# A graph-attention layer on one core: four of sixteen column tiles take their mask from a scaled copy turned round by transfers

## The chip, the core and the metric

One core of one Trainium2 chip. The metric is device time in microseconds (us) of one launch; the profile names the engines PE (TensorE), DVE (VectorE), ACT (ScalarE), POOL (GpSimd) and SP (SyncE).

## What is computed

```python
# x: 8192 x 128 f32, adj: 8192 x 8192 int32 of 0 and 1, a: 256 x 1 f32
h = max(layernorm(x), 0)
t = logmap0(h)                                  # arctanh(|h|) h / |h| by rows
e = leaky_relu(t @ a[:128] + (t @ a[128:]).T, 0.2)
p = softmax(where(adj > 0, e, -9e15), axis=1)
return x + proj(expmap0(p @ t))
```

The score of row i and column j is a leaky relu of a sum of two vectors, so no matrix of scores is ever multiplied out; the matrix work is p @ t, 8192 x 8192 x 129 (the last column of the right side holds ones and gives the softmax's denominator).

## The kernel before, in words

The output rows are worked off in 16 blocks (`NB`) of 512 rows (`BLK` = `R` x 128, R = 4). In each block the 8192 columns are walked in 64 tiles of 128 (`ST`); a tile is one step g, g = 64 b + j. Sixteen tiles are a quarter of 2048 columns (`QW`, `NQ` = 4 quarters in a block). A step holds columns on partitions and the 512 rows along the free axis, so the mask, which lies row by row in memory, has to be turned round for it.

- Entries: GpSimd issues a casting transfer (int32 to bf16) for each item, an item being 128 rows x 2048 columns, into one of four slots of `adj_sb` (`load`). Once loaded, VectorE makes the mask `min(adj, 1)` of two items at a time into the ring `s_sb` (`make_mask`, L611), which holds six quarters (`QRING`). For block 0 ScalarE does that by a sign (L392). A slot of `adj_sb` is free once its mask is made.
- Row maxima: over each item, VectorE takes the largest product of mask and a bf16 row vector (`row_max`, L600). From the four quarters' maxima follows the row offset of the next block (`row_stats`), and from it `diag`, four 128 x 128 diagonal matrices (L657).
- Mask step: TensorE multiplies the mask tile with `diag` into one of five PSUM banks `mb` (`mask_step`, L855, four matmuls of 128 columns a step). This turns the tile round and scales it by the row's offset.
- Of 16 steps, the seven at `D_OF_16` go by VectorE: `t_sb = max(a8row, nb8) + mb` (`step`, L665), then ScalarE takes the exponential (L418). For the other nine ScalarE puts a relu of the score into the bank first (`score`, L405), TensorE adds the mask onto it, and ScalarE takes the exponential from the bank.
- Product: TensorE multiplies `p_sb` with `v` in f32 (`product_step`, L869), eight matmul records a step, into three PSUM banks in turn.

The order on TensorE is written out by hand: for two steps at a time the masks of g+3 and g+4, then the products of g-1 and g. VectorE's order is `dve_block`: after each of seven steps in a quarter (slots 0 to 6) comes a row maximum (slots 0, 2, 4, 6) or a mask of two items (slots 1, 5), for the block that follows; in quarter 3 the row statistics come in slots 3 to 5, and the small work that ends the block before is spread over quarters 0 to 2. `t_sb` has three buffers, `p_sb` four. GpSimd's order is: loads, and between them the products that end the block before (`empties` L331 and L334, `weighted`, `root`, `finish`). SP issues the stores, the loads of `x` and of the score rows.

Of the kernel before, what the change touches and what calls it, by code (L numbers as in the profile page):

```python
# [5 lines left out]
ALU = mybir.AluOpType  # L6
# [7 lines left out]
P = 128  # L14


def gat_kernel(nc: bass.Bass, x: bass.AP, adj: bass.AP, att: bass.AP, out: bass.AP,
# [38 lines left out]

    QRING = 6
    D_OF_16 = (0, 2, 4, 6, 9, 11, 13)
# [8 lines left out]
    with ExitStack() as ctx:  # L67
# [58 lines left out]
        mu_ps = mb[BANKS - 1][:, 0:DV]  # L126
# [5 lines left out]
        adj_in = [sem(f"adj_in{r}") for r in range(R)]  # L132
# [74 lines left out]

        def d_upto(g):

            return g // 16 * len(D_OF_16) + sum(k < g % 16 for k in D_OF_16)  # L210

        def d_at(d):

            return d // len(D_OF_16) * 16 + D_OF_16[d % len(D_OF_16)]

        def a_upto(g):

            return g - d_upto(g)

        def wait_used(engine, quarter):  # L220

            if quarter >= QRING:
                engine.wait_ge(masked, d_upto((quarter - QRING + 1) * SQ))
                engine.wait_ge(summed, a_upto((quarter - QRING + 1) * SQ))

        def wait_mask(engine, item):

            if item < NQ * R:
                engine.wait_ge(signs_act, item + 1)
            else:  # L230
                engine.wait_ge(signs, (item - NQ * R) // 2 + 1)


        @block.sync
        def _(sp):
# [12 lines left out]
            def scores(b):  # L248

                if b != 1:  # L250
                    sp.wait_ge(t_ok, d_upto((b - 1) * ST))
# [14 lines left out]

            scores(1)
            load_x(0)
            scores(2)
            for b in range(3, NB):  # L270
                store(b - 3)
                load_x(b - 2)
                scores(b)
            for b in range(NB - 3, NB - 1):
                store(b)
                load_x(b + 1)
# [9 lines left out]
        def _(pool):  # L286
# [29 lines left out]
            def load(first, n):  # L316

                for item in range(first, min(first + n, NB * NQ * R)):
                    b, k, r = item // (NQ * R), item // R % NQ, item % R
                    if item >= R:  # L320
                        wait_mask(pool, item - R)
                    G.dma_start(adj_sb[:, r * QW:(r + 1) * QW],  # L322
                                adj[b * BLK + r * P:b * BLK + (r + 1) * P, k * QW:(k + 1) * QW]
                                ).then_inc(adj_in[r], 16)
# [41 lines left out]
            load(0, 12)  # L366
            pool.wait_ge(mx_ok, 1)
            G.partition_all_reduce(mxg[:, 0:3], mx[:, 0:3], P, RMAX).then_inc(mxg_ok, 1)
            load(12, 12)
            for b in range(NB):  # L370


                item = (b + 1) * NQ * R
                load(item + 8, 2)
                if b > 0:
                    empties(b)
                    weighted(b)
                load(item + 10, 4)
                if b > 0:
                    root(b)  # L380
                load(item + 14, 4)
                if b > 0:
                    finish(b)
                load(item + 18, 6)
# [3 lines left out]
        def _(act):  # L388
            def sign(item):
                r = item % R  # L390
                act.wait_ge(adj_in[r], 16 * (item // R + 1))
                nc.scalar.activation(mask_at(item // R, r), adj_sb[:, r * QW:(r + 1) * QW], ACT.Sign  # L392
                                     ).then_inc(signs_act, 1)

            def score(g):

                b, j = g // ST, g % ST
                act.wait_ge(a8_in[b % 2], b // 2 * 16 + 16)
                if g < BANKS:
                    act.wait_ge(bits_ok, 1)  # L400
                elif is_d(g - BANKS):
                    act.wait_ge(t_ok, d_upto(g - BANKS + 1))
                else:
                    act.wait_ge(exp_ok, g - BANKS + 1)
                nc.scalar.activation(mb[g % BANKS][:, :], a8row[:, b % 2 * BLK:b % 2 * BLK + BLK], ACT.Relu,  # L405
                                     bias=rbias[:, j:j + 1]).then_inc(score_ok, 1)

            def exp_step(g):
                j = g % ST
                if is_d(g):  # L410
                    act.wait_ge(t_ok, d_upto(g + 1))
                    source, offset = t_sb[:, d_upto(g) % 3, :], bias[:, j:j + 1]
                else:
                    act.wait_ge(summed, a_upto(g + 1))
                    source, offset = mb[g % BANKS][:, :], pbias[:, j:j + 1]
# [19 lines left out]
            def act_block(b):  # L435
                for j in range(ST):
# [6 lines left out]
                    if g + AHEAD < NB * ST and not is_d(g + AHEAD):  # L443
                        score(g + AHEAD)
# [43 lines left out]
            for g in range(AHEAD):  # L488
                if not is_d(g):
                    score(g)  # L490
# [6 lines left out]
        def _(dve):  # L497
# [105 lines left out]
            def make_mask(item):  # L603
# [3 lines left out]
                r = item % R  # L607
                for k in range(2):
                    dve.wait_ge(adj_in[r + k], 16 * (item // R + 1))
                wait_used(dve, item // R)  # L610
                V.tensor_scalar(mask_at(item // R, r, 2), adj_sb[:, r * QW:(r + 2) * QW], 1.0, None, ALU.min  # L611
                                ).then_inc(signs, 1)
# [47 lines left out]
            def step(g):  # L660
                b, j, d = g // ST, g % ST, d_upto(g)
                dve.wait_ge(masked, d + 1)
                if d >= 3:
                    dve.wait_ge(exp_ok, d_at(d - 3) + 1)
                V.scalar_tensor_tensor(t_sb[:, d % 3, :], a8row[:, b % 2 * BLK:b % 2 * BLK + BLK], nb8[:, j:j + 1],  # L665
                                       mb[g % BANKS][:, :], ALU.max, ALU.add).then_inc(t_ok, 1)
# [31 lines left out]

            def dve_block(b):


                finish = b > 0
                dve.wait_ge(a8_in[b % 2], b // 2 * 16 + 16)
                for k in range(NQ):
                    for slot in range(len(D_OF_16)):
                        step(b * ST + k * SQ + D_OF_16[slot])
                        item = (b + 1) * (NQ * R) + 4 * k + 2
                        if finish and (k, slot) == (0, 4):
                            fin_den(b)
                        if finish and (k, slot) == (1, 0):  # L710
                            fin_squares(b)
                        if finish and (k, slot) in ((1, 1), (1, 2)):
                            fin_seed(b, slot - 1)
                        if finish and (k, slot) == (2, 1):
                            fin_norm(b)
                        if finish and (k, slot) == (2, 4):
                            fin_gain(b)
                        if b + 1 < NB and (k, slot) == (3, 3):
                            row_stats(b + 1, 0)
                            row_stats(b + 1, 1)  # L720
                        if b + 1 < NB and (k, slot) == (3, 4):
                            row_stats(b + 1, 2)
                        if b + 1 < NB and (k, slot) == (3, 5):
                            row_stats(b + 1, 3)
                        if slot in (0, 2, 4, 6):
                            next_max(item + slot // 2)
                        if slot in (1, 5):
                            make_mask(item + 2 if slot == 1 else item + 4)
                        if b == 0 and slot == 3 and k < 2:
                            next_max(NQ * R + k)  # L730

# [12 lines left out]
            for item in (NQ * R, NQ * R + 2):  # L744
                make_mask(item)
# [45 lines left out]
        def _(pe):  # L791
# [35 lines left out]
            for bank in mb[0:BANKS - 1]:  # L827
                for r in range(R):
                    last = T.matmul(bank[:, r * P:(r + 1) * P], identb[:, :], identb[:, :],
# [11 lines left out]
            def mask_step(g):  # L841

                b, j = g // ST, g % ST
                if j == 0:
                    pe.wait_ge(diag_ok, b + 1)
                if g == BANKS - 1:
                    pe.wait_ge(mu_out, 1)
                if not is_d(g):
                    pe.wait_ge(score_ok, a_upto(g + 1))
                elif g >= BANKS and is_d(g - BANKS):  # L850
                    pe.wait_ge(t_ok, d_upto(g - BANKS + 1))
                elif g >= BANKS:
                    pe.wait_ge(exp_ok, g - BANKS + 1)
                for r in range(R):
                    last = T.matmul(mb[g % BANKS][:, r * P:(r + 1) * P],  # L855
                                    mask_at(g // SQ, r)[:, j % SQ * P:(j % SQ + 1) * P],
# [4 lines left out]
            def product_step(g, pairs=(0, 1)):  # L861
                b, j = g // ST, g % ST
                pe.wait_ge(exp_ok, g + 1)
                for pair in pairs:
                    if j == 0 and b > 0:
                        pe.wait_ge(acc_out, 2 * b - 2 + pair)
                    for r in (2 * pair, 2 * pair + 1):
                        c = bank_of(b, pair) + r % 2 * DV
                        last = T.matmul(acc[:, c:c + DV], p_sb[:, g % 4, r * P:(r + 1) * P], v[:, j, :],  # L869
# [42 lines left out]
```

## Time and profile before

| | |
|---|---|
| median of 3 runs | 1307.52 us (1306.26 to 1307.91) |
| profiled execution, whole time | 1307.17 us |
| its span | 1305.4 us |
| busy PE / DVE / ACT / POOL | 1249.7 / 1108.3 / 1101.8 / 427.3 us |
| share of the 16 DMA engines, casting loads / SP's transfers | 56.1% / 5.1% |

The first 100 us prepare vectors and the masks of block 0; then come 16 blocks, 73.48 us each once the pattern repeats, and some 10 us of ending. A row of the timeline gives start, duration, engine, line, operation, output and inputs; in brackets stands how long the engine idled just before it and what released it. Durations of operations that follow one another overlap a little, so a cost on an engine is best read from start to start.

### The profile page before, as it was taken

How to read it: one execution, taken by the hardware profiler on the slowest of the kernel's cores; microseconds unless marked ns; L12 is line 12 of the kernel's file. 1: busy time of each engine (PE TensorE's matmuls, PEld its weight loads, DVE VectorE, ACT ScalarE, POOL GpSimd, SP SyncE). 2: the span in 40 equal slices, each digit the busy share in tenths (PEclk: the TensorE clock that was granted, in tenths of full speed). 3: DMA queues.
4: the chain of work that ended last, by engine and by line, in shares of the span. 5: the costliest groups of instructions: out<-in, count | busy, mean ns of one | idle time of the engine just before them, and what ended most of it. 6: DMA issues, size and time to landing. Idle time of an engine off the chain costs nothing.

```text
span 1305.4 us, 32145 instructions
## 1 busy us (share of the span) xinstructions
PE 1249.7 (96%) x12689; PEld 1234.5 (95%) x12689; DVE 1108.3 (85%) x1582; ACT 1101.8 (84%) x1802; POOL 427.3 (33%) x569
## 2 busy tenths in 40 slices
PE   6767997999999999999999999999999999999997
PEld 6667997999999999999999999999999999999996
DVE  7698977899989999899989999899989999899323
ACT  7895886888888888888888888888888888888885
POOL 1101105253342425253342425253342425243110
PEclk9997998999999999999999999999999999999998
DMA  9566574676658666676658666676658666672000
GB/s 231 109 137 130 105 131 81 131 132 122 128 107 154 115 130 120 132 130 122 128 108 154 113 131 119 133 129 123 126 111 154 112 130 120 134 128 60 2 17 9
DMA packets 64919, 153.10 MB, mean 117 GB/s; under 512 B 5312, under 2 KB 29952, under 8 KB 64768
## 3 DMA queue, kind: packets, MB, share of 16 engines
q0 software_dynamic: 36864, 134.23, 56.1%
q1 hardware_dynamic: 27904, 16.81, 5.1%
q8 instruction: 99, 1.62, 0.5%
q14 instruction: 52, 0.43, 0.1%
HBM read 281.02 MB, written 4.23 MB: 219 GB/s over the span
## 4 chain that ended last, share of the span: by engine, by line
PE 88%; issue 4%; ACT 3%; DVE 2%; DMA 2%; POOL 0%; SPq 0%; DVEq 0%; ACTq 0%; POOLq 0%
PE acc L869 70%; PE mb L855 17%; ACT s_sb L392 1%; DMA adj_sb<-in_adj_dram 1%; ACT mb L405 1%; DMA v<-in_x_dram 1%; ACT v L455 0%; ACT s_sb L463 0%; SPq L237 0%; DVE junk L600 0%; DVE p_sb L600 0%; POOL adj_sb L322 0%; DVE s_sb L611 0%; DVE v L595 0%; DVE t_sb L665 0%
## 5 line engine op out<-in xcount | busy, mean ns | idle before, releaser
L869 PE MATMUL acc<-v,p_sb 128*128 128x129 f32 x8192 | 1030.8, 279 | 0.8 <-ACT p_sb L418 0.8
L869 PEld LDWEIGHTS acc<-v,p_sb 128*128 128x128 f32 x8192 | 959.9, 193 | 1.1 <-ACT p_sb L418 1.1
L600 DVE CUSTOM_DVE_ANT_0 junk<-s_sb,brow 128x2048 bf16<-128x2048 bf16 x248 | 574.7, 2317 | 0.0
L665 DVE SCALAR_TENSOR_TENSOR t_sb<-a8row,nb,mb 128x512 f32<-128x512 f32 x448 | 331.9, 741 | 156.8 <-PE mb L855 155.9
L418 ACT ACTIVATE p_sb<-mb,pbias 128x512 f32<-128x512 f32 x576 | 386.4, 678 | 67.1 <-PE acc L869 62.1
L418 ACT ACTIVATE p_sb<-t_sb,bias 128x512 f32<-128x512 f32 x448 | 321.9, 719 | 106.5 <-DVE t_sb L665 86.8
L405 ACT ACTIVATE mb<-a8row,rbias 128x512 f32<-128x512 f32 x576 | 392.0, 681 | 0.0
L322 POOL DMA_DIRECT2D adj_sb<-in_adj_dram x256 | 138.6, 545 | 641.9 <-DVE s_sb L611 583.9
L855 PE MATMUL mb<-diag,s_sb 128*128 128x128 bf16 x4096 | 316.8, 220 | 17.2 <-ACT mb L405 9.8
L855 PEld LDWEIGHTS mb<-diag,s_sb 128*128 128x128 bf16 x4096 | 273.7, 98 | 27.0 <-ACT mb L405 14.0
L611 DVE TENSOR_SCALAR s_sb<-adj_sb 128x4096 bf16<-128x4096 bf16 x120 | 150.9, 1258 | 3.4 <-DMA adj_sb<-in_adj_dram 3.4
L361 POOL TENSOR_TENSOR ob<-vb,fs 128x512 f32<-128x512 f32 x15 | 43.3, 2884 | 103.4 <-DVE fs L696 103.4
L339 POOL TENSOR_TENSOR vb<-acc_sb,fs 128x512 f32<-128x512 f32 x15 | 43.1, 2870 | 18.4 <-DVE fs L670 18.4
L331 POOL TENSOR_TENSOR fm<-musum,flag 128x516 f32<-128x516 f32 x15 | 35.4, 2363 | 10.9 <-issue 10.8
L809 PEld LDWEIGHTS acc<-avec,s_sb 128*128 128x128 f32 x128 | 28.9, 331 | 7.6 <-ACT s_sb L463 7.6
L352 POOL TENSOR_TENSOR fs<-con,fs 128x4 f32<-128x4 f32 x45 | 33.9, 753 | 3.5
L392 ACT ACTIVATE s_sb<-adj_sb 128x2048 bf16<-128x2048 bf16 x16 | 30.6, 1915 | 3.9 <-DMA adj_sb<-in_adj_dram 3.8
L809 PE MATMUL acc<-avec,s_sb 128*128 128x2 f32 x128 | 28.6, 345 | 5.0 <-ACT s_sb L463 5.0
L363 POOL TENSOR_TENSOR ob<-ob,xb 128x512 f32<-128x512 f32 x15 | 31.2, 2080 | 1.2
L342 POOL TENSOR_TENSOR sq<-vb 128x512 f32<-128x512 f32 x15 | 27.7, 1844 | 1.2
L803 PE MATMUL mb<-ident,v 128*128 128x128 f32 x64 | 17.3, 430 | 10.9 <-ACT v L455 10.9
L334 POOL TENSOR_TENSOR acc_sb<-acc_sb,fm 128x516 f32<-128x516 f32 x15 | 19.2, 1282 | 24.0 <-ACT acc_sb L428 22.9
(121 smaller groups left out, 332.2 us busy)
## 6 DMA issues: line engine op xcount, KB each, us to landing
adj_sb<-in_adj_dram POOLq DMA_DIRECT2D x256, 512.0 KB, 6.9
v<-in_x_dram SPq DMA_DIRECT2D x8, 512.0 KB, 7.3
a8row<-a_rows_dram SPq DMA_DIRECT2D x16, 256.0 KB, 7.1
xb<-in_x_dram SPq DMA_DIRECT2D x16, 256.0 KB, 9.7
out_dram<-ob SPq DMA_DIRECT2D x15, 256.0 KB, 5.7
out_dram<-ob SPq DMA_DIRECT2D x2, 128.0 KB, 1.9
avec<-in_att_dram SPq DMA_DIRECT2D x2, 0.5 KB, 3.6
a_rows_dram<-tr_a SPq DMA_DIRECT2D x1, 32.0 KB, 6.5
```

Source lines behind the costliest of these rows:

```text
L322: G.dma_start(adj_sb[:, r * QW:(r + 1) * QW], adj[b * BLK + r * P:b * BLK + (r + 1) * P, k * QW:(k + 1) * QW]).then_inc(adj_in[r], 16)
L339: G.tensor_tensor(vb[:, :, :], acc_sb[:, :, 0:D], over_rows(fs[:, 0, :], D), ALU.mult).then_inc(vb_ok, 1)
L361: chain(G.tensor_tensor(ob[:, :, :], vb[:, :, :], over_rows(fs[:, 10, :], D), ALU.mult))
L392: nc.scalar.activation(mask_at(item // R, r), adj_sb[:, r * QW:(r + 1) * QW], ACT.Sign).then_inc(signs_act, 1)
L405: nc.scalar.activation(mb[g % BANKS][:, :], a8row[:, b % 2 * BLK:b % 2 * BLK + BLK], ACT.Relu, bias=rbias[:, j:j + 1]).then_inc(score_ok, 1)
L418: nc.scalar.activation(p_sb[:, g % 4, :], source, ACT.Exp, bias=offset).then_inc(exp_ok, 1)
L600: V.tensor_tensor_reduce(product, mask_at(item // R, r), brow[:, k * QW:(k + 1) * QW], 1.0, -1.0, ALU.mult, ALU.max, pm[:, r, k:k + 1]).th ...
L611: V.tensor_scalar(mask_at(item // R, r, 2), adj_sb[:, r * QW:(r + 2) * QW], 1.0, None, ALU.min).then_inc(signs, 1)
L665: V.scalar_tensor_tensor(t_sb[:, d % 3, :], a8row[:, b % 2 * BLK:b % 2 * BLK + BLK], nb8[:, j:j + 1], mb[g % BANKS][:, :], ALU.max, ALU.ad ...
L809: last = T.matmul(ab_ps[:, t, :], u_t[:, t * P:(t + 1) * P], avec[:, :], start=True, stop=True)
L855: last = T.matmul(mb[g % BANKS][:, r * P:(r + 1) * P], mask_at(g // SQ, r)[:, j % SQ * P:(j % SQ + 1) * P], diag[:, b % 2 * BLK + r * P:b ...
L869: last = T.matmul(acc[:, c:c + DV], p_sb[:, g % 4, r * P:(r + 1) * P], v[:, j, :], start=(j == 0 and r % 2 == 0), stop=True, skip_group_ch ...
```

## The change

The columns of four of the seven VectorE steps (`T_OF_16`) no longer go through TensorE. Those four tiles are, by a renaming of columns within the quarter (`tile_of`, `col_of`), the last 512 columns of it. For each quarter VectorE multiplies them by the row offset into `sc` (`scale`, four operations of 128 x 512 bf16), SP issues one transposing transfer from `sc` into one of two buffers `mt`, and `step` adds from `mt` where it added from the bank. The other twelve tiles of 16 keep the mask step. `scale` of the next quarter stands in slot 3, of the next block's first quarter in slot 5, behind `row_stats`.

The casting transfers write straight into the ring, `make_mask` and ScalarE's sign work in place, `adj_sb` is gone. A load of a quarter (four items in a row) waits until the ring's slot has been used up by TensorE and by `scale`. The transposes stand in SP's queue between its other transfers. GpSimd does one small product of constants before the blocks begin. The sum of `v` for empty rows moves from the last bank `mb` to `acc`.

```diff
+    D_OF_16 = (0, 2, 4)
+    T_OF_16 = (6, 9, 11, 13)
+    V_OF_16 = D_OF_16 + T_OF_16
...
-        adj_sb = sb("adj_sb", [P, R * QW], BF16)
+        sc = sb("sc", [P, R * TC * P], BF16)
+        mt = sb("mt", [P, 2, R * TC, P], BF16)
...
+            def transpose(q):
+                sp.wait_ge(scaled, q + 1)
+                if q >= 2:
+                    sp.wait_ge(t_ok, v_upto((q - 1) * SQ))
+                sp.dma_start_transpose(mt[:, q % 2, :, :], sc[:, :]).then_inc(mt_in[q % 2], 16)
...
+            transpose(0)
+            for b in range(NB):
+                transpose(b * NQ + 1)
+                if 0 < b < NB - 1:
+                    scores(b + 1)
+                transpose(b * NQ + 2)
+                transpose(b * NQ + 3)
+                if b > 0:
+                    store(b - 1)
+                    load_x(b)
+                if b + 1 < NB:
+                    transpose(b * NQ + 4)
...
+            def load(q):
+                if q >= QRING:
+                    pool.wait_ge(masked, d_upto((q - QRING + 1) * SQ))
+                    pool.wait_ge(summed, a_upto((q - QRING + 1) * SQ))
+                    pool.wait_ge(scaled, q - QRING + 1)
+                for r in range(R):
+                    G.dma_start(mask_at(q, r), adj[...]).then_inc(adj_in[(q * R + r) % (QRING * R)], 16)
...
+            for q in range(NQ):
+                load(q)
             pool.wait_ge(mx_ok, 1)
             G.partition_all_reduce(mxg[:, 0:3], mx[:, 0:3], P, RMAX).then_inc(mxg_ok, 1)
+            pool.wait_ge(ab_ok, 1)
+            for q in range(NQ, QRING):
+                load(q)
+            chain(G.tensor_tensor(fs[:, 1, :], con[:, C_HALF, :], con[:, C_HALF, :], ALU.mult))
             for b in range(NB):
                 if b > 0:
+                    load(b * NQ + 5)
                     empties(b)
                     weighted(b)
+                load(b * NQ + 6)
                 if b > 0:
                     root(b)
+                load(b * NQ + 7)
                 if b > 0:
                     finish(b)
+                load(b * NQ + 8)
...
+            def scale(q):
+                if q > 0:
+                    dve.wait_ge(mt_in[(q - 1) % 2], 16 * ((q - 1) // 2 + 1))
+                for r in range(R):
+                    last = V.tensor_scalar(sc[:, r * TC * P:(r + 1) * TC * P], mask_at(q, r)[:, MC:QW],
+                                           rs[:, 4, r:r + 1], None, ALU.mult)
+                last.then_inc(scaled, 1)
...
             def step(g):
+                if is_d(g):
+                    dve.wait_ge(masked, d_upto(g) + 1)
+                    offsets = bank(g)[:, :]
+                else:
+                    q, c = g // SQ, T_OF_16.index(g % 16)
+                    dve.wait_ge(mt_in[q % 2], 16 * (q // 2 + 1))
+                    offsets = mt[:, q % 2, :, :].rearrange("p (r c) k -> p r c k", c=TC)[:, :, c, :]
...
-            for item in (NQ * R, NQ * R + 2):
-                make_mask(item)
+            scale(0)
...
             def mask_step(g):
+                if is_t(g):
+                    return
```

## Rows read from the trace of the kernel before

**Rows 1.** The page: busy time by engine, and the chain that ended last.
```profile
PE 1249.7 (96%) x12689; PEld 1234.5 (95%) x12689; DVE 1108.3 (85%) x1582; ACT 1101.8 (84%) x1802; POOL 427.3 (33%) x569
...
PE 88%; issue 4%; ACT 3%; DVE 2%; DMA 2%; POOL 0%; SPq 0%; DVEq 0%; ACTq 0%; POOLq 0%
```

**Rows 2.** Busy time by engine in one whole block of the repeating pattern.
```profile
600.00:673.48 73.48, 73.37 (x770) 72.80 (x769) 66.53 (x85) 63.84 (x105) 28.38 (x37) 1.00 0.67 127
```

**Rows 3.** Timeline: TensorE over one pair of steps, and VectorE back to back.
```profile
606.88 0.61 PE L855 MATMUL mb<-diag,s_sb 128*128 128x128 bf16 x8
607.33 2.00 PE L869 MATMUL acc<-v,p_sb 128*128 128x129 f32 x16
609.17 0.61 PE L855 MATMUL mb<-diag,s_sb 128*128 128x128 bf16 x8
...
667.66 0.75 DVE L665 SCALAR_TENSOR_TENSOR t_sb<-a8row,nb,mb 128x512 f32<-128x512 f32 x1
668.32 2.29 DVE L600 CUSTOM_DVE_ANT_0 junk<-s_sb,brow 128x2048 bf16<-128x2048 bf16 x1
670.53 0.74 DVE L665 SCALAR_TENSOR_TENSOR t_sb<-a8row,nb,mb 128x512 f32<-128x512 f32 x1
```

**Rows 4.** VectorE's groups from 276 to 1188 us: busy, mean ns | idle before.
```profile
L600 DVE CUSTOM_DVE_ANT_0 junk<-s_sb,brow 128x2048 bf16<-128x2048 bf16 x200 | 463.9, 2320 | 0.0
L665 DVE SCALAR_TENSOR_TENSOR t_sb<-a8row,nb,mb 128x512 f32<-128x512 f32 x348 | 257.6, 740 | 84.3 <-PE mb L855 83.4
L611 DVE TENSOR_SCALAR s_sb<-adj_sb 128x4096 bf16<-128x4096 bf16 x100 | 126.1, 1261 | 0.0
```

**Rows 5.** Timeline of `diag` and a mask; two lines' durations (ns, min/median/max).
```profile
176.97 0.74 DVE L657 TENSOR_SCALAR diag<-identb,rs 128x128 bf16<-128x128 bf16 x4
177.62 1.22 DVE L611 TENSOR_SCALAR s_sb<-adj_sb 128x4096 bf16<-128x4096 bf16 x1
...
L784 DVE SCALAR_TENSOR_TENSOR ob<-vb,fs,xb x4: 346/347/352, 1302.0 to 1302.7; 128x128 f32<-128x128 f32 x4
...
L760 DVE SCALAR_TENSOR_TENSOR acc_sb<-musum,flag,acc x4: 344/344/350, 1295.4 to 1296.2; 128x129 f32<-128x129 f32 x4
```

**Rows 6.** Timeline from 609 to 613 us: VectorE beside GpSimd.
```profile
609.02 2.14 POOL L363 TENSOR_TENSOR ob<-ob,xb 128x512 f32<-128x512 f32 x1
610.60 2.70 DVE L600 CUSTOM_DVE_ANT_0 junk<-s_sb,brow 128x2048 bf16<-128x2048 bf16 x1
```

**Rows 7.** Transfers of that block by queue; adjacency loads, and landing of `xb` (min/median/max).
```profile
q0 software_dynamic: 2304, 8.39, 62.5%
q1 hardware_dynamic: 1200, 0.79, 4.4%
...
adj_sb<-in_adj_dram POOLq DMA_DIRECT2D x256, 512.0 KB, 6.9
...
DMA to landing us min/median/max: 3.1/9.7/15.0
```

**Rows 8.** Timeline around GpSimd's first product of the block loop.
```profile
195.82 0.61 PE L855 MATMUL mb<-diag,s_sb 128*128 128x128 bf16 x8
198.50 1.04 POOL L331 TENSOR_TENSOR fm<-musum,flag 128x516 f32<-128x516 f32 x1 [10.78 <-issue]
205.39 1.03 PE L855 MATMUL mb<-diag,s_sb 128*128 128x128 bf16 x8 [7.12 <-ACT mb L405]
209.74 0.61 PE L855 MATMUL mb<-diag,s_sb 128*128 128x128 bf16 x8
```

**Rows 9.** The start of block 0: timeline, and busy time and clock from 100 us.
```profile
101.77 2.35 DVE L611 TENSOR_SCALAR s_sb<-adj_sb 128x4096 bf16<-128x4096 bf16 x2
104.24 0.73 DVE L665 SCALAR_TENSOR_TENSOR t_sb<-a8row,nb,mb 128x512 f32<-128x512 f32 x1
111.27 1.23 DVE L611 TENSOR_SCALAR s_sb<-adj_sb 128x4096 bf16<-128x4096 bf16 x1 [3.43 <-DMA adj_sb<-in_adj_dram]
...
100.00:128.00 28.00, 22.03 (x183) 21.03 (x184) 24.14 (x35) 16.09 (x26) 4.68 (x8) 0.76 0.71 134
```

More of the change, by code:

```diff
@@ L131, in gat_kernel @@
         a_in = sem("a_in")
-        adj_in = [sem(f"adj_in{r}") for r in range(R)]
+        adj_in = [sem(f"adj_in{i}") for i in range(QRING * R)]
+        scaled = sem("scaled")
+        mt_in = [sem(f"mt_in{i}") for i in range(2)]
         consts = sem("consts")
@@ L206, in is_d, with is_t, is_v, tile_of @@
             return g % 16 in D_OF_16
-        def d_upto(g):
-            return g // 16 * len(D_OF_16) + sum(k < g % 16 for k in D_OF_16)
-        def d_at(d):
-            return d // len(D_OF_16) * 16 + D_OF_16[d % len(D_OF_16)]
-        def a_upto(g):
[L218 to L224, printed above, removed]
+        def is_t(g):
+            return g % 16 in T_OF_16
+        def is_v(g):
+            return g % 16 in V_OF_16
+        def tile_of(g):
+            k = g % 16
+            if is_t(g):
+                return SQ - TC + T_OF_16.index(k)
+            return k - sum(t < k for t in T_OF_16)
+        def col_of(g):
+            return g % ST // SQ * SQ + tile_of(g)
+        def upto(g, steps):
+            return g // 16 * len(steps) + sum(k < g % 16 for k in steps)
+        def d_upto(g):
+            return upto(g, D_OF_16)
+        def v_upto(g):
+            return upto(g, V_OF_16)
+        def v_at(n):
+            return n // len(V_OF_16) * 16 + V_OF_16[n % len(V_OF_16)]
+        def a_upto(g):
+            return g - v_upto(g)
+        def m_upto(g):
+            return g - upto(g, T_OF_16)
+        def bank(g):
+            return mb[m_upto(g) % BANKS]
+        def bank_before(g):
+            n = m_upto(g) - BANKS
+            per = 16 - TC
+            return n // per * 16 + [k for k in range(16) if k not in T_OF_16][n % per]
         def wait_mask(engine, item):
@@ L231, in wait_mask, with wait_entries @@
                 engine.wait_ge(signs, (item - NQ * R) // 2 + 1)
+        def wait_entries(engine, item):
+            q = item // R
+            engine.wait_ge(adj_in[item % (QRING * R)], 16 * (q // QRING + 1))
         @block.sync
@@ L314, in over_tiles @@
                 return square.unsqueeze(1).broadcast_to([P, R, square.shape[-1]])
[L316 to L324, printed above, removed]
+            def load(q):
+                if q >= NB * NQ:
+                    return
+                b, k = q // NQ, q % NQ
+                if q >= QRING:
[3 more added lines that the diff above has]
+                for r in range(R):
+                    G.dma_start(mask_at(q, r), adj[b * BLK + r * P:b * BLK + (r + 1) * P, k * QW:(k + 1) * QW]
+                                ).then_inc(adj_in[(q * R + r) % (QRING * R)], 16)
             def empties(done):
@@ L442, in act_block @@
                         save_acc(b - 1, SAVE_AT.index(j))
-                    if g + AHEAD < NB * ST and not is_d(g + AHEAD):
+                    if g + AHEAD < NB * ST and not is_v(g + AHEAD):
                         score(g + AHEAD)
@@ L488, in _ @@
             for g in range(AHEAD):
-                if not is_d(g):
+                if not is_v(g):
                     score(g)
@@ L703, in dve_block @@
                 dve.wait_ge(a8_in[b % 2], b // 2 * 16 + 16)
                 for k in range(NQ):
[L705 to L718, printed above, removed]
+                    item = (b + 1) * (NQ * R) + R * k
@@ new lines, in dve_block @@
+                    for slot in range(len(V_OF_16)):
+                        step(b * ST + k * SQ + V_OF_16[slot])
+                        if b > 0:
+                            finish(b, k, slot)
+                        if slot == 0:
+                            if (b, k) != (0, 0):
+                                next_max(item + 1)
+                            else:
+                                make_mask(item)
+                        if slot == 1:
+                            make_mask(item + 2)
+                        if slot == 2:
+                            next_max(item + 2)
+                        if slot == 3 and k < NQ - 1:
+                            scale(b * NQ + k + 1)
+                            if b == 0 and k < 2:
+                                next_max(NQ * R + k)
+                        if slot == (4 if k < NQ - 1 else 3):
+                            next_max(item + 3)
+                        if slot == 4 and k == NQ - 1 and b + 1 < NB:
@@ L729, in dve_block @@
-                        if b == 0 and slot == 3 and k < 2:
-                            next_max(NQ * R + k)
+                        if slot == 5:
+                            if k == NQ - 1 and b + 1 < NB:
+                                row_stats(b + 1, 2)
+                                row_stats(b + 1, 3)
+                                scale(b * NQ + k + 1)
+                            make_mask(item + 4)
+                        if slot == 6:
+                            next_max(item + 4)
@@ L825, in _ @@
             pe.wait_ge(brow_sb, NT // 4)
-            for bank in mb[0:BANKS - 1]:
+            for full in mb:
                 for r in range(R):
-                    last = T.matmul(bank[:, r * P:(r + 1) * P], identb[:, :], identb[:, :],
+                    last = T.matmul(full[:, r * P:(r + 1) * P], identb[:, :], identb[:, :],
                                     start=(r == 0), stop=True, skip_group_check=True)
```

122 lines of the change are left out of this document (57 added, 65 removed).

## The prediction

> **What bounds the kernel now.** I read the page first: TensorE is busy for 96% of the span and carries 88% of the chain that ended last, and VectorE and ScalarE follow at 85% and 84% [rows 1]. Shares over the span hide stages, so next comes one block of the repeating pattern, 73.48 us long [rows 2]. There TensorE is busy for all but 0.1 us at full clock, VectorE for 66.53 us, ScalarE for 63.84 us. So in the blocks TensorE sets the pace, and VectorE has 6.95 us to spare. Its idle time bears that out: 83.4 of the 84.3 us that it waits over 912 us of blocks are waits for a mask bank from TensorE [rows 4]. Two places lie outside the pattern: block 0, with a clock of 0.76 and a wait on a transfer [rows 9], and GpSimd's first product [rows 8].
>
> **TensorE's masks.** A pair of steps takes 609.17 - 606.88 = 2.29 us, of which the two masks take 607.33 - 606.88 = 0.45 us [rows 3], 0.225 us a step. A block loses 16 mask steps: 16 x 0.225 = 3.6 us, and TensorE would need 73.48 - 3.6 = 69.9 us. This lies wholly on the path, until another engine is later.
>
> **VectorE's additions.** `scale` adds 16 operations of 128 x 512 a block. No such operation is in the trace; its nearest rows are `diag`, the same operation with a row's scalar on 128 columns, and the mask on 4096 [rows 5]. Four `diag` cost 177.62 - 176.97 = 0.65 us start to start, 0.163 each, the last lasting 0.25. From 0.25 us at 128 columns to 1.22 at 4096 a column costs 0.97 / 3968 = 0.244 ns, so 384 more cost 0.094 us and one `scale` operation 0.257 us. That is 1.03 us a quarter, 4.1 us a block. The far bound is `diag`'s whole cost per column, 4 x 0.163 = 0.65 us an operation, 10.4 us a block; below 0.163 each (2.6 us a block) it can't go. I take the line between the rows, because both are this operation on bf16.
>
> The four changed steps read the offset from SBUF and not from PSUM. The same operation with two SBUF inputs takes 346 ns (L784), with one in PSUM 344 ns (L760) [rows 5], so I take them at today's 0.66 us start to start [rows 3], no gain and no loss.
>
> They now have two SBUF inputs, as the row maximum has. One row maximum that starts under a GpSimd product lasts 2.70 us and not the 2.29 of an undisturbed one [rows 3, 6]; on the mean it is 2.320, 0.03 over it, or 1.3% [rows 4]. The mask's mean is 1.261 against 1.22, 3%. On 16 x 0.66 us of steps and 4.1 us of `scale` that is 0.15 + 0.15 = 0.3 us a block. The Trainium skill, SBUF — State Buffer, "Who interferes with whom", says that such an instruction and a GpSimd instruction that reads SBUF exclude each other for the whole of it; its sum is the fourth rival.
>
> So VectorE needs 66.5 + 4.1 + 0.3 = 70.9 us a block, 1 us more than TensorE, and becomes the bound. ScalarE's work is the same, 63.8 us, and fits. Waits for masks mostly go: only slots 0 to 2 still wait for TensorE, and its masks run three to four steps ahead (3 x 1.1 us). I add 0.1 us for what is left: 71.0 us, a saving of 2.5 us in each of blocks 1 to 14, 35 us in all. In the last block VectorE has no masks or maxima to make, so TensorE sets the pace and 3.6 us go.
>
> **The transposes.** A quarter's transfer (512 KB) is issued by SP after slot 3 (step 6) and must have landed by step 6 of the next quarter: 16 x 1.1 us less the step and `scale`, about 15.7 us. For a block's first quarter it is issued at slot 5 behind `row_stats`: about 10 us. No transpose is in the trace. The nearest rows: an adjacency load of equal size lands after 6.9 us; `xb`, 256 KB in 512 packets, after 3.1 to 15.0, median 9.7 [rows 7]. I take 7 to 10 us, hidden, by the load of equal size. If it is made of 256-byte rows it has 2048 packets, four times `xb`'s, and the far end is 3.1 + 4 x (9.7 - 3.1) = 29.5 us, hidden no more; below it is hidden too, so a faster one gains nothing. The Trainium skill (Advanced Engine Details and Errata, "X-Bar Transpose (TRN2)") puts transposes at 350 to 400 GB/s, an estimate of 1.5 us each; the sum would be the same, and no row here shows it.
>
> A wait is added on SP: behind a transpose stand the next score rows (needed a block later, 60 us of cover), the store and the load of `xb`. The transpose of the next block's first quarter stands behind the store, which waits for GpSimd's last two products. They start from slot 4 of quarter 2 and the second takes 2.14 us [rows 6]; at 3 us for the first, an estimate from its width, they are done some 15 us ahead of slot 5 of quarter 3. If that cover is gone, VectorE waits.
>
> **Loads into the ring.** The four loads of a quarter now start together when TensorE has used up the slot, about 12 us ahead of the first in-place mask (slot 5) and 20 ahead of the second. Casting loads take 62.5% of the engines' time, 0.625 x 18.4 = 11.5 us a quarter [rows 2, 7], so the first two land after some 8 us, all after 14: hidden by 4 us. GpSimd's products stand between the loads as before; each group of them ends before its quarter does.
>
> **GpSimd's first product.** Today it is preceded by 10.78 us in which GpSimd waits for nothing that the profile shows. Behind it VectorE, ScalarE and TensorE stop: from 195.82 to 205.39 one pair takes 9.57 us and not 2.29, and the next, to 209.74, 4.35 [rows 8]: 7.3 + 2.1 = 9.3 us on the path. In the change a product runs at about 65 us, with nothing due from GpSimd until quarter 0 is used up (about 120 us). All 9.3 us go.
>
> **Block 0.** Two masks (2.35 us) ahead of it give way to one `scale` (1.0), and the 3.43 us wait on a load goes, since block 1's first loads are issued long before [rows 9]. Its first transposed step may wait about 1 us for the first transfer. With VectorE's usual pace after that I take 5 us less for the start and block 0 together.
>
> **Sum.** Against the profiled execution's 1307.17 us (0.35 below the median): 35 + 3.6 + 9.3 + 5 = 53 us. Forecast 1255 us.
>
> **The rivals.**
> 1. TensorE stays the bound, since VectorE's costs overlap better: 15 x 1.1 us more, 1239 us. For it: `diag`'s lower bound. Against it: the 4.1 us by rows.
> 2. The block-first transposes come late. Where one lands L us after its issue, VectorE stops for L - 10 once a block. At L = 12.5 that is 2.5 x 15 = 38 us: 1293 us. For it: `xb`'s 15.0.
> 3. Transposes in small packets that take turns with the loads' (slower). A load packet takes 0.625 x 16 x 73.48 / 2304 = 0.319 us of an engine, one of SP's 0.044 x 16 x 73.48 / 1200 = 0.043 [rows 2, 7]. With 128 packets an engine, the block-first transpose sends some 48 in the 2 us before the next quarter's 36 load packets come; 36 more take turns (36 x 0.362 = 13.0), the last 44 take 1.9: 17 us and 2 to complete, 9 late. 15 x 9 = 135 us: about 1390 us. It decides from L = 13.5, where 3.5 us a block eat the 53 us saved. The DMA engines' share would be 62.5 + 4.4 + 128 x 0.043 / 18.4 = 97%, so hardly any slack. Against it: what the nearest row in bytes shows.
> 4. GpSimd and VectorE exclude each other. GpSimd's own work without its 16 loads of 0.53 us is about 20 us of a block [rows 2], so about 9 of the 32 new operations would start under a product of some 2 us and wait 1 us on the mean: 9 us a block, 1255 + 126 = 1381 us. Against it: the longest stretch of a row maximum, 0.4 us. By that page's rule the trace agrees only that they disturb each other.
> 5. The early product doesn't take the 10.78 us with it, because something else causes them: 1264 us.
>
> **How the numbers follow.** Chances: forecast (1245 to 1268) 0.46; rival 1 0.08; rival 2 0.13; rival 3 0.22; rival 4 or `scale` at its far bound 0.05; rival 5 0.06. Anything under 1304.9 is faster by over 0.2%, about what a measurement here can tell from no change. All but rivals 3 and 4 are faster, less 0.02 of rival 2: 0.71; same 0.03; slower 0.26. The range goes from 1237 (rival 1) to 1340: it takes in rivals 2 and 5 and the milder half of late transposes; what is left out is the severe form and the far bounds, under 0.2.
>
> **What would show it.** A step each: TensorE's L855 group a quarter smaller (3072 matmuls), blocks of 71 us with VectorE over 98% busy and TensorE's waits pointing at ScalarE and VectorE; `scale` at 0.34 us an operation; no VectorE wait on `mt`'s transfer, landing under 10 us; no idle time of 10 us on GpSimd after 180 us; the first L665 near 103. It is wrong if L665 or the scale line waits on a transfer in every block, or if the DMA share nears 1.

## The result, and the profile after

| | before | after |
|---|---|---|
| median | 1307.42 us (14 runs) | 1310.07 us (14 runs) |
| ratio, 95% interval | | 1.0021 [1.0013, 1.003] |
| span of the profiled execution | 1305.4 us | 1308.3 us |
| one block of the repeating pattern | 73.48 us | 75.10 us |

The change makes the kernel 0.2% slower, 2.65 us, where 53 us less were forecast. The page of the changed kernel, busy time by engine and the chain that ended last, answers to [rows 1]:

```profile
PE 1201.4 (92%) x11669; PEld 1175.1 (90%) x11669; DVE 1234.9 (94%) x1838; ACT 1084.3 (83%) x1802; POOL 495.6 (38%) x570
...
PE 64%; DVE 17%; issue 11%; ACT 5%; DMA 1%; SPq 0%; DVEq 0%; ACTq 0%; POOL 0%; POOLq 0%
```

TensorE lost 48 us of work as meant. VectorE gained 127 us, and 17% of the chain now runs on it, where it was 2%. One block of the pattern shows it more plainly than the page; the columns are stretch, length, busy PE, PEld, DVE, ACT, POOL, clock, DMA share and GB/s, to be held against [rows 2]:

```profile
600.00:675.10 75.10, 70.60 (x707) 69.27 (x706) 74.93 (x101) 62.81 (x104) 32.81 (x37) 1.00 0.79 152
```

VectorE is busy for all but 0.2 us: it is the bound, as forecast. But it needs 74.9 us for its block and not 70.9. Its groups show where the 4 us lie, read over the same 912 us of blocks as [rows 4]; mean duration in ns, then idle time:

```profile
L660 DVE CUSTOM_DVE_ANT_0 junk<-s_sb,brow 128x2048 bf16<-128x2048 bf16 x195 | 455.9, 2338 | 0.0
L742 DVE SCALAR_TENSOR_TENSOR t_sb<-a8row,nb,mt 128x512 f32<-128x512 f32 x196 | 175.8, 897 | 0.0
L670 DVE TENSOR_SCALAR s_sb<-s_sb 128x4096 bf16<-128x4096 bf16 x97 | 140.9, 1452 | 0.0
L742 DVE SCALAR_TENSOR_TENSOR t_sb<-a8row,nb,mb 128x512 f32<-128x512 f32 x144 | 105.9, 736 | 0.0
L679 DVE TENSOR_SCALAR sc<-s_sb,rs 128x512 bf16<-128x512 bf16 x196 | 55.3, 341 | 0.0
```

The same line, L742, has two rows: the step on PSUM means 736 ns, the step on a turned tile 897. The mask went from 1261 to 1452 ns. `scale` has the 0.34 us that were worked out. No row waits for anything: the time is inside the operations. The timeline of VectorE and GpSimd shows what it is:

```profile
625.57 3.26 DVE L660 CUSTOM_DVE_ANT_0 junk<-s_sb,brow 128x2048 bf16<-128x2048 bf16 x1
625.58 1.10 POOL L388 TENSOR_TENSOR fm<-musum,flag 128x516 f32<-128x516 f32 x1
...
631.22 2.28 DVE L660 CUSTOM_DVE_ANT_0 junk<-s_sb,brow 128x2048 bf16<-128x2048 bf16 x1
631.52 3.11 POOL L391 TENSOR_TENSOR acc_sb<-acc_sb,fm 128x516 f32<-128x516 f32 x1 [4.85 <-ACT acc_sb L488]
633.43 1.75 DVE L742 SCALAR_TENSOR_TENSOR t_sb<-a8row,nb,mt 128x512 f32<-128x512 f32 x1
...
640.14 1.37 POOL L399 TENSOR_TENSOR sq<-vb 128x512 f32<-128x512 f32 x1
640.53 2.06 DVE L670 TENSOR_SCALAR s_sb<-s_sb 128x4096 bf16<-128x4096 bf16 x1
```

GpSimd's product L391 starts while a row maximum runs, and lasts 3.11 us; in a stretch in which VectorE stood still (in the kernel without the early product, below) the same product took 1.27. It ends at 634.63. The turned step that begins at 633.43 has 1.20 us of it left and lasts 1.01 us longer than the 0.74 us of an undisturbed one. The mask at 640.53 has 0.98 us of L399 left and lasts 0.85 longer. I went through every turned step, row maximum and mask between 276 and 1188 us: 72 are stretched, about six a block. Of these, 61 begin under a product of GpSimd, ten (row maxima, as at 625.57) 0.01 us ahead of one, and one 0.3 us ahead. The stretch is what is left of the product, less 0.1 to 0.2 us. Together they are 64.7 us, 5.3 us a block. In the kernel before the same count is 12.0 us, 0.97 a block. That difference, 4.3 us a block, accounts for the miss: 65.6 (VectorE's 66.53 us of a block before, less the 0.97) + 4.1 (`scale`) + 5.3 = 75.0 us, against 75.1 measured.

The Trainium skill (SBUF — State Buffer, "Who interferes with whom") says just that: a VectorE instruction with two SBUF inputs, or in a two-port fast mode, and a GpSimd instruction that reads SBUF take turns, each for its whole length. The trace agrees, with the stretches above. A step on PSUM is not held up: in the kernel before, 62 of them begin under a product with over 0.4 us left, and none lasts longer than 0.75 us.

### The profile page after: what moved, and what is told of

Its sections match the earlier page's. It is cut to its first block, busy times and chain, and to the rows that moved or that the text cites. A ratio compares the mean times of both kernels' runs of the same rounds, so it can differ in the third digit from the quotient of the medians.

```text
span 1308.3 us, 30481 instructions
## 1 busy us (share of the span) xinstructions
PE 1201.4 (92%) x11669; PEld 1175.1 (90%) x11669; DVE 1234.9 (94%) x1838; ACT 1084.3 (83%) x1802; POOL 495.6 (38%) x570
## 3 DMA queue, kind: packets, MB, share of 16 engines
q1 hardware_dynamic: 161024, 50.38, 20.3%
## 4 chain that ended last, share of the span: by engine, by line
PE 64%; DVE 17%; issue 11%; ACT 5%; DMA 1%; SPq 0%; DVEq 0%; ACTq 0%; POOL 0%; POOLq 0%
PE acc L965 53%; PE mb L950 11%; DVE junk L660 9%; DVE t_sb L742 4%; ACT mb L465 2%; DVE s_sb L670 2%; ACT s_sb L453 1%; DMA s_sb<-in_adj_dram 1%; DMA v<-in_x_dram 1%; ACT v L515 0%; DVE sc L679 0%; DVE pm L660 0%; ACT acc_sb L488 0%; ACT s_sb L523 0%; SPq L280 0%
## 5 line engine op out<-in xcount | busy, mean ns | idle before, releaser
L950 PE MATMUL mb<-diag,s_sb 128*128 128x128 bf16 x3072 | 260.6, 220 | 54.9 <-ACT mb L465 46.2
L380 POOL DMA_DIRECT2D s_sb<-in_adj_dram x256 | 139.0, 565 | 378.6 <-PE mb L950 358.6
L950 PEld LDWEIGHTS mb<-diag,s_sb 128*128 128x128 bf16 x3072 | 212.3, 98 | 73.9 <-ACT mb L465 58.1
L742 DVE SCALAR_TENSOR_TENSOR t_sb<-a8row,nb,mt 128x512 f32<-128x512 f32 x256 | 227.1, 888 | 3.1 <-ACT p_sb L478 3.0
L742 DVE SCALAR_TENSOR_TENSOR t_sb<-a8row,nb,mb 128x512 f32<-128x512 f32 x192 | 141.5, 737 | 34.0 <-PE mb L950 34.0
L670 DVE TENSOR_SCALAR s_sb<-s_sb 128x4096 bf16<-128x4096 bf16 x120 | 172.9, 1441 | 0.0
L391 POOL TENSOR_TENSOR acc_sb<-acc_sb,fm 128x516 f32<-128x516 f32 x15 | 45.0, 2997 | 90.8 <-ACT acc_sb L488 90.8
L679 DVE TENSOR_SCALAR sc<-s_sb,rs 128x512 bf16<-128x512 bf16 x256 | 73.3, 346 | 0.0
L405 POOL TENSOR_TENSOR fs<-fs,con 128x4 f32<-128x4 f32 x15 | 31.0, 2067 | 89.2 <-DVE fs L759 89.2
L409 POOL TENSOR_TENSOR fs<-con,fs 128x4 f32<-128x4 f32 x45 | 62.8, 1396 | 3.5
L453 ACT ACTIVATE s_sb<-s_sb 128x2048 bf16<-128x2048 bf16 x16 | 30.8, 1926 | 0.5 <-DMA s_sb<-in_adj_dram 0.5
```

The costliest lines, as they stand in the source:

```text
L380: G.dma_start(mask_at(q, r), adj[b * BLK + r * P:b * BLK + (r + 1) * P, k * QW:(k + 1) * QW]).then_inc(adj_in[(q * R + r) % (QRING * R)], 16)
L391: G.tensor_tensor(acc_sb[:, :, :], acc_sb[:, :, :], fm[:, :, :], ALU.add).then_inc(acc_ok, 1)
L409: chain(G.tensor_tensor(w, con[:, C_3HALF, :], w, ALU.subtract))
L670: V.tensor_scalar(of, of, 1.0, None, ALU.min).then_inc(signs, 1)
L679: last = V.tensor_scalar(sc[:, r * TC * P:(r + 1) * TC * P], mask_at(q, r)[:, MC:QW], rs[:, 4, r:r + 1], None, ALU.mult)
L742: V.scalar_tensor_tensor(t, scores, nb8[:, j:j + 1], offsets, ALU.max, ALU.add).then_inc(t_ok, 1)
```

## The experiments

Theory 1 is that GpSimd's products hold VectorE up. The main rival is that the new operations, or the transposing transfers beside them, are dearer by themselves. Each run was timed against the kernel before on the same chip, whose medians were 1307.0 to 1307.3 us. Groups of VectorE below are from 276 to 1150 us.

**GpSimd's wide products narrowed.**

```diff
-chain(G.tensor_tensor(ob[:, :, :], vb[:, :, :], over_rows(fs[:, 10, :], D), ALU.mult))
+chain(G.tensor_tensor(ob[:, :, 0:1], vb[:, :, 0:1], over_rows(fs[:, 10, :], 1), ALU.mult))
   # and the other five wide products of the block's end likewise
```

> The changed kernel with GpSimd's wide products of the block's end (L388, L391, L396, L399, L418, L420 of the changed kernel) cut from 512 or 516 columns to 4, so the output leaves out most of these products. Theory 1 (a VectorE operation with two SBUF inputs, or in the fast mode, stands until the GpSimd product that runs ends): in the trace of the changed kernel these waits are 5.3 us a block over the undisturbed durations; with the wide products gone at most 1 us a block stays, the block goes from 75.1 to about 70.5 us, and the whole to 1310 - 14 x 4.6 = about 1245 us. The step on turned tiles then means 0.75 us or less, the mask 1.25 or less. Rival (the new operations or the transposing transfers slow VectorE themselves, with or without GpSimd): no change within 4 us, 1306 to 1312, and the step on turned tiles still means 0.9.

Measured: 1236.64 us, ratio 0.9463 [0.9449, 0.9477]. A block takes 69.82 us. Its VectorE groups, and busy time in a stretch as long as a block before:

```profile
L662 DVE CUSTOM_DVE_ANT_0 junk<-s_sb,brow 128x2048 bf16<-128x2048 bf16 x200 | 455.8, 2279 | 0.0
L744 DVE SCALAR_TENSOR_TENSOR t_sb<-a8row,nb,mt 128x512 f32<-128x512 f32 x201 | 149.1, 742 | 0.0
L672 DVE TENSOR_SCALAR s_sb<-s_sb 128x4096 bf16<-128x4096 bf16 x100 | 121.9, 1219 | 0.0
```

```profile
600.00:673.48 73.48, 73.46 (x744) 72.84 (x744) 73.20 (x110) 66.81 (x109) 29.74 (x37) 1.00 0.89 166
```

All three operations fall to their undisturbed durations (the turned step to 742 ns, as the step on PSUM), with the same transposes, loads and scaling in place. The rival falls. TensorE and VectorE are now both busy nearly all the time: without the collisions the change is worth 3.66 us a block, the 3.6 us of TensorE's masks, and VectorE fits beside TensorE, where the forecast had it 1 us behind. As this kernel leaves out most of GpSimd's products, its time is no goal that the change could reach.

**Two of those products done twice.**

```diff
+chain(G.tensor_tensor(sq[:, :, :], vb[:, :, :], vb[:, :, :], ALU.mult))
 G.tensor_tensor(sq[:, :, :], vb[:, :, :], vb[:, :, :], ALU.mult).then_inc(sq_ok, 1)
   # and the product L418 likewise
```

> The changed kernel with two of GpSimd's wide products (L399 and L418) done twice each. Theory 1: VectorE is the bound and each further product meets one VectorE operation for 0.8 to 1.1 us: 1.6 to 2.2 us a block more, about 1310 + 14 x 1.9 = 1337 us. Rival: GpSimd has over half of its time free, and its longer work is hidden: 1310 us within 3.

Measured: 1331.59 us, ratio 1.019 [1.0173, 1.0207]; 76.65 us a block, 1.55 more. GpSimd is busy for 41% of the span, so its own time isn't short. The rival falls: the dose acts through VectorE, whose stretches go from 5.3 to 7.0 us a block:

```profile
L744 DVE SCALAR_TENSOR_TENSOR t_sb<-a8row,nb,mt 128x512 f32<-128x512 f32 x184 | 186.1, 1011 | 0.0
```

**Two turned tiles in place of four.**

```diff
-D_OF_16 = (0, 2, 4);  T_OF_16 = (6, 9, 11, 13)
+D_OF_16 = (0, 2, 4, 9, 13);  T_OF_16 = (6, 11)
```

> The changed kernel with two turned tiles in a quarter (steps 6 and 11) and not four; the steps 9 and 13 go by TensorE and PSUM again. TensorE then needs 73.48 - 8 x 0.225 = 71.7 us a block, VectorE 65.6 undisturbed + 16 x 0.19 of scale = 68.7 us. Theory 1 (GpSimd's products cost VectorE what its operations with two SBUF inputs or in the fast mode meet; steps on PSUM give them room): waits of 2 to 3.5 us a block, so 71.7 to 72.2 us a block and 1310 - 14 x 3.1 = about 1267 us (1260 to 1275). Rival (the waits don't depend on how many steps read SBUF): 68.7 + 5.3 = 74.0 us a block, 1295 us.

Measured: 1331.0 us, ratio 1.0183 [1.0166, 1.0199]; 76.66 us a block. Both expectations missed:

```profile
L742 DVE SCALAR_TENSOR_TENSOR t_sb<-a8row,nb,mb 128x512 f32<-128x512 f32 x228 | 168.6, 740 | 22.7 <-PE mb L950 22.7
...
L742 DVE SCALAR_TENSOR_TENSOR t_sb<-a8row,nb,mt 128x512 f32<-128x512 f32 x92 | 97.5, 1059 | 0.0
```

The stretches are 5.8 us a block, no less than with four tiles: three turned steps a block are stretched, as many as before, on half as many steps. Steps 6 and 11 are slots 3 and 5, right behind the row maxima under which GpSimd's products start. And VectorE now also waits 2.0 us a block for masks from TensorE (22.7 us over 11.4 blocks), perhaps because the tiles that needed no mask were its slack; that is argued, not shown. Taking away two turned steps that met no product changed nothing in the stretches; whether the place is what counts, the next run asks.

**Four turned tiles in other slots.**

```diff
-D_OF_16 = (0, 2, 4);  T_OF_16 = (6, 9, 11, 13)
+D_OF_16 = (0, 6, 11);  T_OF_16 = (2, 4, 9, 13)
```

> The changed kernel with the same number of turned tiles, four in sixteen, but the steps on PSUM put elsewhere: steps 0, 6, 11 by TensorE and 2, 4, 9, 13 turned (slots 1, 2, 4, 6), where the change has 0, 2, 4 and 6, 9, 11, 13. With two turned tiles at steps 6 and 11 the waits were as large (5.8 us a block) as with four, so it is the place that counts. Theory 1: slots 3 and 5 are where GpSimd's products L391, L396 and L418 hold VectorE; a step on PSUM runs beside them for 0.66 us. Waits of about 2.3 us a block (0.4 behind L391, 0.2 to 0.4 for the others, 0.98 for L388) instead of 5.3: 72.0 us a block, 1310 - 14 x 3.1 = 1267 us (1258 to 1275). Rival (what counts is how many VectorE operations read two SBUF inputs, wherever they stand): 1310 us within 4.

Measured: 1295.14 us, ratio 0.9909 [0.9894, 0.9924]; 73.69 us a block.

```profile
L742 DVE SCALAR_TENSOR_TENSOR t_sb<-a8row,nb,mt 128x512 f32<-128x512 f32 x190 | 161.5, 850 | 0.0
L670 DVE TENSOR_SCALAR s_sb<-s_sb 128x4096 bf16<-128x4096 bf16 x95 | 117.4, 1236 | 0.0
L742 DVE SCALAR_TENSOR_TENSOR t_sb<-a8row,nb,mb 128x512 f32<-128x512 f32 x142 | 105.0, 740 | 11.3 <-PE mb L950 10.9
```

The rival (1310 us) falls: the same operations in the same number, in other places, take 1.4 us a block less. So the place counts, and not the number alone. The stretches fall from 5.3 to 2.8 us a block (0.3 of it on `scale`), near the 2.3 expected; the mask is almost free of them. The time was still missed by 28 us: 0.9 us a block is a new wait for masks, and products that no longer met the mask met the turned step behind it. Block 0 also takes 75.64 us in place of 71.85; 2.39 us of that is a wait for the first transpose, which is now needed earlier.

**Two wide products on ScalarE.**

```diff
-G.tensor_tensor(vb[:, :, :], acc_sb[:, :, 0:D], over_rows(fs[:, 0, :], D), ALU.mult)
+nc.scalar.activation(vb[:, r, :], acc_sb[:, r, 0:D], ACT.Copy, scale=fs[:, 0, r:r + 1])   # r = 0 to 3, after step 12
   # and the product L418 likewise, after step 44
```

> The changed kernel with two of GpSimd's wide products (L396 and L418, both a row's factor times 512 columns) made by ScalarE, four operations of 128 columns each, after steps 12 and 44 of the block. Theory 1: the two VectorE operations that wait 0.78 us each for them don't any more, perhaps also those behind; ScalarE's 2.4 us more are hidden in its 11 us of idle time: 1.6 to 2.4 us a block less, 1310 - 14 x 2 = about 1282 us (1276 to 1288). Rival (the wait moves to the next product, or ScalarE's operations come on the path): 1305 us or more.

Measured: 1279.28 us, ratio 0.9785 [0.9768, 0.9802]; 72.98 us a block, 2.1 less, as expected. ScalarE's work is hidden:

```profile
600.00:672.98 72.98, 70.20 (x707) 69.25 (x706) 72.44 (x101) 65.08 (x113) 26.46 (x34) 1.00 0.83 156
```

**Both together.**

> The same other places for the turned tiles, together with the two wide products on ScalarE (that kernel alone took 1279 us, 72.98 us a block, with 1.0 us of waits a block on turned steps and 1.7 on row maxima). Theory 1: the 1.0 us goes to under 0.3: 72.2 us a block, about 1268 us, hardly better than the other places alone, as both take the same waits away. Rival (the gains add up): 1245 us or less.

Measured: 1278.82 us, ratio 0.9783 [0.9767, 0.9799]; 72.56 us a block. VectorE's steps, here from 276 to 1188 us:

```profile
L755 DVE SCALAR_TENSOR_TENSOR t_sb<-a8row,nb,mt 128x512 f32<-128x512 f32 x202 | 150.7, 746 | 0.0
L755 DVE SCALAR_TENSOR_TENSOR t_sb<-a8row,nb,mb 128x512 f32<-128x512 f32 x151 | 111.8, 741 | 12.4 <-PE mb L963 11.7 <-ACT p_sb L473 0.3
```

The stretches of the turned step are gone, as expected, but VectorE waits 1.0 us a block for masks in their place. The rival falls, as the gains don't add up, and the 1268 us expected were missed by 11. Against ScalarE's products alone a block is 0.42 us shorter, but block 0 takes 75.65 us and not 71.86, so the two kernels can't be told apart by their times. They are the fastest of the study that compute the whole, 2.2% below the kernel before.

**The early product alone**, in the kernel before.

```diff
             load(12, 12)
+            chain(G.tensor_tensor(fs[:, 1, :], con[:, C_HALF, :], con[:, C_HALF, :], ALU.mult))
             for b in range(NB):
```

> The kernel before with one line of the change alone: GpSimd's small product of constants after its first loads. If the 10.78 us ahead of the first product go with it, the 9.3 us on the path go: 1298 us. If they come again at the first wide product: 1307 us.

Measured: 1297.79 us, ratio 0.993 [0.9915, 0.9945]: 9.4 us, against 9.3 worked out. One line of the change, alone, gains 0.7%.

**The changed kernel without the early product.**

> The changed kernel without the early product. The 11 us come again at the first wide product. VectorE is the bound there and stands for some 4 us until the product is made, as in the kernel with the ring alone, or longer: 1314 to 1319 us. Rival (loads far enough ahead hide it all): 1310 us.

Measured: 1314.67 us, 4.6 us more than with it. The timeline of GpSimd and of VectorE:

```profile
187.49 1.04 POOL L388 TENSOR_TENSOR fm<-musum,flag 128x516 f32<-128x516 f32 x1 [11.40 <-issue]
188.61 1.27 POOL L391 TENSOR_TENSOR acc_sb<-acc_sb,fm 128x516 f32<-128x516 f32 x1
...
189.92 0.18 DVE L745 RECIPROCAL fs<-acc_sb 128x4 f32<-128x4 f32 x1 [5.23 <-POOL acc_sb L391]
```

The 11 us come again, as expected, and VectorE stands 5.23 us. The rest is hidden, as with the ring alone (next).

**The ring alone**, without turned tiles and early product.

```diff
-T_OF_16 = (6, 9, 11, 13)
+T_OF_16 = ()                 # D_OF_16 = (0, 2, 4, 6, 9, 11, 13); no scale, no transpose, no early product
```

> The changed kernel with the turned tiles taken back (all seven steps of VectorE through TensorE again, no scale, no transposes) and without the early product: what is left of the change is the loads into the ring, masks in place, and five ready banks. Theory 1: TensorE is the bound as before at 73.5 us a block; only the start of block 0 gains, 3 to 5 us: 1303 us. Rival (loads of four items in a burst, or masks in place, cost VectorE or GpSimd something on the path): 1308 us or more, with blocks over 73.6 us.

Measured: 1296.63 us, ratio 0.9924 [0.991, 0.9939], 6 us better than expected. The blocks take 73.55 us, so loads in a row of four and masks in place cost 0.07 us a block, 1 us in all. More than the start was gained. The first product comes as late as ever, but the block in which it stands takes 77.78 us and not 82.55, from VectorE's first step to its next first step: 4.2 us over the pattern and not 9.1. The largest part of this is one pair on TensorE:

```profile
188.99 0.61 PE L937 MATMUL mb<-diag,s_sb 128*128 128x128 bf16 x8
194.11 0.62 PE L937 MATMUL mb<-diag,s_sb 128*128 128x128 bf16 x8 [2.67 <-ACT mb L455]
```

It takes 5.12 us and not 2.29, where [rows 8] show 9.57 and 4.35. The start and block 0 are 7.2 us shorter (VectorE's first step of block 1 is at 174.41 us, before at 181.63).

**Ring and early product.**

> The loads into the ring and masks in place together with the early product, without turned tiles. Without the early product this kernel took 1296.6 us; there the first wide product still waited 11.2 us, but TensorE lost only 2.8 us by it (one pair of 5.1 us and not 2.29). So 1294 us. Rival (the two gains add up, 10.5 and 9.4): 1287 us.

Measured: 1291.93 us, ratio 0.9881 [0.9866, 0.9896]. The early product is worth 4.7 us here, where 2.8 were expected: the block with the product, and not only its one pair, sets the price. The rival falls too: the two gains don't add up, as they partly hide the same wait. All of the change but the turned tiles is thus worth 1.2%; the turned tiles, as placed, turn that into a loss of 0.2%: 1310.1 - 1291.9 = 18 us. In this kernel VectorE's stretches are 1.2 us a block, near the 0.97 of the kernel before, so they come with the turned tiles and not with the ring.

## Why the prediction was wrong, point by point

Set against the kernel with the early product alone (span 1296.1 us), VectorE's first steps in blocks 1 and 15 tell where the 12.2 us more come from. The first two rows are of that kernel, the others of the changed one:

```profile
181.40 0.75 DVE L666 SCALAR_TENSOR_TENSOR t_sb<-a8row,nb,mb 128x512 f32<-128x512 f32 x1
1209.01 0.75 DVE L666 SCALAR_TENSOR_TENSOR t_sb<-a8row,nb,mb 128x512 f32<-128x512 f32 x1 [1.82 <-PE mb L856]
...
174.83 0.75 DVE L742 SCALAR_TENSOR_TENSOR t_sb<-a8row,nb,mb 128x512 f32<-128x512 f32 x1
1224.87 0.75 DVE L742 SCALAR_TENSOR_TENSOR t_sb<-a8row,nb,mb 128x512 f32<-128x512 f32 x1 [1.67 <-PE mb L950]
```

That is 6.6 us less in the start and block 0, 22.4 more in blocks 1 to 14, and 3.7 less in the last block and the end.

- **The bound.** Right: TensorE before, VectorE after, at 99.8% busy.
- **TensorE's masks.** Right: 3072 in place of 4096 matmuls, and 69.82 us a block when nothing else is late (69.9 worked out).
- **`scale`.** Right: 0.341 us an operation, four in 1.13 us (3 x 0.257 + 0.344 = 1.12 worked out).
- **The four changed steps and the collisions.** Here the prediction failed. The step itself is as dear as on PSUM, as taken from L784 and L760 [rows 5]. But 0.3 us a block was put down for collisions with GpSimd; they rose by 4.3. The error was in how [rows 6] were read. The row maximum of 2.70 us starts at 610.60, and the product beside it ends at 609.02 + 2.14 = 611.16: 0.56 us were left of it, and the stretch of 0.42 was that rest. It was taken for the most that a collision costs; it was only the rest of a product that was nearly done. Then the mean of those stretches was carried over to the new operations, as if meeting a product were a property of the operation. It is one of the place: before, VectorE had 28 steps a block that read PSUM, which run beside a product, and 6.95 us of idle time. A product ran beside these for the most part, and four a block kept 0.3 to 0.6 us for the mask or row maximum that came next, as these rows of the kernel before show:

```profile
605.93 3.01 POOL L361 TENSOR_TENSOR ob<-vb,fs 128x512 f32<-128x512 f32 x1 [5.51 <-DVE fs L696]
607.97 0.74 DVE L665 SCALAR_TENSOR_TENSOR t_sb<-a8row,nb,mb 128x512 f32<-128x512 f32 x1
608.63 1.39 DVE L611 TENSOR_SCALAR s_sb<-adj_sb 128x4096 bf16<-128x4096 bf16 x1
609.94 0.73 DVE L665 SCALAR_TENSOR_TENSOR t_sb<-a8row,nb,mb 128x512 f32<-128x512 f32 x1
```

The change took 16 of the 28 steps and all the idle time away. Which of the two weighs more, no run separates.

- **The fourth rival** named this mechanism, and the Trainium skill's page its rule, and it got a chance of 0.05 or less, on the ground that no row maximum was stretched by more than 0.4 us. That ground was the misreading above. Its price, 9 us a block, was twice the measured 4.3: it let nine of the 32 new operations meet a product at random. Six operations a block were stretched, by 0.8 to 1.1 us, of which three were turned steps, two masks, one a row maximum and none a `scale`.
- **Transposes.** Right that they are hidden: they land in 4.2 to 7.9 us, and neither the waits of rival 2 nor those of rival 3 came. But that transposes take turns with load packets was hardly put to the test; the rows are below.
- **Loads into the ring, first product, block 0.** Right: 0.07 us a block for the loads, 9.4 us for the product (9.3 forecast), 6.6 us for start and block 0 (5 forecast). That the ring alone takes half of the product's stall away was not seen.
- **The last block.** Right: 3.7 us for 3.6.
- **The other signs** named ahead: VectorE never waits on a transfer of `mt`, and its first step is at 102.98 us, as put. That GpSimd never stands for 10 us did not come as put: it does so in the blocks, up to 16.3 us at a time, but there it waits for TensorE to use up a slot of the ring, and not without a releaser as in the 10.78 us. The length of the block failed.

With 5.3 - 0.97 in place of 0.3 the block comes to 75.0 us, and with it 1255 to about 1310 us: the one term is the miss. That 1310 us lies between 1237 and 1340 is luck: the upper end was put there for late transposes, which did not come.

What stays open: some row maxima whose record starts 0.2 to 0.6 us ahead of a product's are stretched too (3.84 us in the kernel with ScalarE's products, under L389); GpSimd's spans are rough, and no run settles which took its turn first. Giving the turned steps one operand in PSUM, which would let them run beside a product, was not tried.

## What to carry to other kernels

When a wait shows as a longer operation and not as idle time, compare its duration with the rest of what ran on the other engine when it began: stretches that equal that rest again and again point to an exclusion, and their largest value in a trace is no bound on them. Before an operand moves from PSUM to SBUF on VectorE, look which GpSimd products ran beside that step; slack that another engine's work quietly used is part of the price. When a change has several parts, time them apart: here two small ones were worth 1.2%, and the large one ate it.

## What the runs showed of the hardware that was not expected

The transposing transfers landed sooner than the nearest rows had it. SP's queue and their issues on the page of the changed kernel (median us from issue to landing), and the minimum, median and maximum of landing, from the rows of `mt`:

```profile
q1 hardware_dynamic: 161024, 50.38, 20.3%
...
mt<-sc SPq DMA_TRANSPOSE x64, 4.5
```

```profile
DMA to landing us min/median/max: 4.2/4.5/7.9
```

SP's queue has (161024 - 27904) / 64 = 2080 more packets for each transpose: they are the 256-byte rows of the third rival, with 32 over. But each takes (20.3% - 5.1%) x 16 x 1308.3 / 133120 = 0.024 us of an engine, and a transpose lands in 4.5 us; the prediction's estimate of 1.5 us is not reached. The third rival's turns with the loads' packets would have made it 19 us. They are not refuted by this: the transposes mostly ran while hardly any load was under way. The queues from 656 to 660 us, in which one whole transpose lies, and the worst case of the trace, from 675.7 to 682.9 us:

```profile
q1 hardware_dynamic: 2080, 0.52, 69.4%
q0 software_dynamic: 2, 0.00, 0.8%
...
q1 hardware_dynamic: 3136, 1.05, 86.2%
q0 software_dynamic: 62, 0.19, 19.9%
```

In 45 of the 64 transposes at most 3 of a quarter's 576 load packets start between the first and the last of the transpose's own packets, and in none more than 56. The engines are free of loads for a part of each quarter, and most of the transposes fell into it. `xb`, whose 9.7 us [rows 7] gave the far end, lands in 3.5 us in the changed kernel, and in 4.5 us with the ring alone and no transposes. So its 9.7 us were no property of its packets alone; whether the grouped loads or its own place in SP's queue made it quicker, no run separates.
